# Reordered instruction lists in a graph network over 32 batches on one core

**Trace summary.** The page is one execution under the profiler, slowest core; times in us unless marked ns, Lnnn a source line. Parts: engine busy times, 40 slices in busy tenths (PEclk is TensorE's granted clock), DMA queues, the critical chain, the costliest instruction groups (busy, mean ns, idle before and its releaser), DMA issues.

```text
span 512.0 us, 7535 instructions
## 1 busy us (share of the span) xinstructions
PE 438.6 (86%) x2220; PEld 177.9 (35%) x2220; DVE 401.6 (78%) x696; ACT 298.1 (58%) x633; POOL 203.1 (40%) x905
## 2 busy tenths in 40 slices
PE   0545898958599998999799998999799999999996
PEld 0112333313133433444244432444233444444432
DVE  5999986957698987898798878898788856683453
ACT  2975596444787667675786478566776384014300
POOL 2526473335256127342547036522637041614100
PEclk9875999877899999999999998999989999999999
DMA  8980000335500665045801582064701240043016
GB/s 304 376 351 1 1 1 1 120 126 188 224 2 0 248 209 203 1 175 158 325 0 45 204 326 87 0 231 143 285 1 51 115 165 1 7 180 145 0 57 272
DMA packets 19401, 68.21 MB, mean 133 GB/s; under 512 B 1824, under 2 KB 2464, under 8 KB 19360
## 3 DMA queue, kind: packets, MB, share of 16 engines
q1 hardware_dynamic: 19360, 67.73, 35.3%
HBM read 34.17 MB, written 33.55 MB: 132 GB/s over the span
## 4 chain that ended last, share of the span: by engine, by line
DVE 41%; PE 28%; issue 11%; ACT 9%; POOL 7%; POOLq 2%; DMA 1%; SPq 0%; DVEq 0%
PE ps L430 22%; DVE hl L1023 10%; DVE hl L1032 9%; DVE xs L1048 7%; ACT hl L621 4%; DVE bn L1001 4%; ACT hf L612 3%; PE ps L441 3%; DVE idx L1072 2%; PE pm L474 2%; POOL gat L798 2%; DVE fv L1064 2%; DVE kind L1081 1%; DVE fv L1076 1%; ACT hl L633 1%
## 5 line engine op out<-in xcount | busy, mean ns | idle before, releaser
L430 PE MATMUL ps<-hl,wh 128*128 128x512 f16 x1024 | 312.3, 387 | 41.1 <-DVE hl L1032 19.7
L430 PE MATMUL ps<-hl,wl 128*128 128x512 f16 x512 | 198.1, 387 | 0.0
L430 PEld LDWEIGHTS ps<-hl,wh 128*128 128x128 f16 x1024 | 95.1, 99 | 176.8 <-issue 41.0
L612 ACT ACTIVATE hf<-xs,nbias,rstd 128x1024 f32<-128x1024 f32 x64 | 79.2, 1238 | 61.5 <-POOL nbias L784 56.4
L1023 DVE TENSOR_TENSOR hl<-hf,hl 128x1024 f16<-128x1024 f32 x64 | 77.5, 1214 | 30.5 <-ACT hl L621 30.4
L633 ACT ACTIVATE hl<-ps 128x512 f16<-128x512 f32 x128 | 74.4, 595 | 45.8 <-PE ps L441 45.8
L1032 DVE SCALAR_TENSOR_TENSOR hl<-ps,hl 128x1024 f16<-128x1024 f32 (+1 forms) x73 | 75.9, 1083 | 25.9 <-ACT hl L633 25.9
L1048 DVE SCALAR_TENSOR_TENSOR xs<-ps,sc,xs 128x1024 f32<-128x1024 f32 (+1 forms) x71 | 78.9, 1138 | 8.6 <-PE ps L441 8.5
L430 PEld LDWEIGHTS ps<-hl,wl 128*128 128x128 f16 x512 | 50.9, 99 | 62.9 <-issue 4.3
L1001 DVE BATCH_NORM_STATS2 bn<-xs 128x6 f32<-128x512 f32 x104 | 66.7, 678 | 5.7 <-DMA xs<-x_dram 5.7
L621 ACT ACTIVATE hl<-hf 128x1024 f16<-128x1024 f32 x64 | 67.6, 1056 | 2.0
(11 more groups left out here) (138 smaller groups left out, 444.5 us busy)
## 6 DMA issues: line engine op xcount, KB each, us to landing
xs<-x_dram SPq DMA_DIRECT2D x62, 512.0 KB, 7.6
out_dram<-xs SPq DMA_DIRECT2D x31, 1024.0 KB, 5.1
xs<-x_dram SPq DMA_DIRECT2D x4, 256.0 KB, 3.7
out_dram<-xs SPq DMA_DIRECT2D x4, 256.0 KB, 2.1
wt<-adj_t_dram SPq DMA_DIRECT2D x1, 256.0 KB, 9.5
b1r<-b_row_dram SPq DMA_DIRECT2D x1, 128.0 KB, 9.7
b2r<-b_row_dram SPq DMA_DIRECT2D x1, 128.0 KB, 11.1
cs<-consts_dram SPq DMA_DIRECT2D x1, 84.5 KB, 9.3
```

What stands on the lines that cost most here:

```text
L430: pe.matmul(bank(i, m), w[:, k, o], hl[:, slot, part, k, cols], start=(k == 0 and w is wh and part == 0), stop=False)
L612: act.activation(hf[:, c % NHF], xs[:, n % NX, k], ACT.Relu, bias=nbias[:, n % RB, k:k + 1], scale=rstd[:, n % RB, k:k + 1], accum_out=s_a ...
```

**Old kernel.**

| | before |
|---|---|
| median of 3 runs (lowest, highest) | 518.44 us (513.32, 519.33) |
| the profiled execution, its span | 513.84 us, 512.0 us |
| mean granted clock of TensorE | 0.952 |
| TensorE busy, share of the span | 438.6 us, 86% |
| VectorE busy, share | 401.6 us, 78% |
| ScalarE busy, share | 298.1 us, 58% |
| GpSimd busy, share | 203.1 us, 40% |
| chain that ended last, by engine | VectorE 41%, TensorE 28%, issue 11%, ScalarE 9%, GpSimd 7% |

**Computes.**

```python
h = jnp.maximum(_layernorm(x, axis=-1), 0.0)          # x is (32, 256, 1024) float32
# graph: each batch's 1024 nodes, neighbours by the mean feature of h
fv  = h.mean(axis=1); nf = fv / norm(fv)
sim = nf[:, :, None] * nf[:, None, :]
idx = top_k(sim, 9)[1][..., 1:]
adj = symmetric 0/1 matrix of idx, diagonal 1
# two graph layers, W is the 256 x 256 adj input of the model
g1 = relu((adj / deg) @ (h^T @ W.T + b1))
g2 =      (adj / deg) @ (g1  @ W.T + b2)
out = x + g2^T
```

**Patch.** The lists of ScalarE, VectorE and GpSimd are put in another order. Roots, reciprocals and coefficients stand earlier, and the first batch of the next group gets its h at the end of a group. Group 1 has lists of its own. Batch 11's statistics are taken by ScalarE in place of VectorE, and TensorE computes group 2's means later in group 1.

```diff
--- before.py
+++ after.py
@@ -328,7 +328,7 @@
 
         def on_scalar(n):
 
-            return n == NX - 2 or n >= NX and n == ends(GROUP[n]) - 1
+            return n in (NX - 2, NX - 1) or n >= NX and n == ends(GROUP[n]) - 1
 
         def on_scalar_in(g):
 
@@ -522,10 +522,12 @@
                     for u in us[i:i + 2]:
                         if g > 0 or us.index(u) >= EARLY:
                             main(*u)
+                        if g == 1 and i == 6:
+                            means(2, us.index(u) - i)
                     rows(*us[i:i + 2])
                     if i == (2 if g == 0 else 0):
                         times_q1(g)
-                    if g > 0 and i in (2, 4) and is_group(g + 1):
+                    if g > 1 and i in (2, 4) and is_group(g + 1):
                         means(g + 1, i // 2 - 1)
                 us = units(g, 2) + units(g, 3)
                 main(*us[0])
@@ -642,11 +644,17 @@
                     act.activation(v1[:, g % 2, m], pm_q[:, m], ACT.Relu, bias=b1[:, m:m + 1]
                                    ).then_inc(v1_ready, 1)
 
...
@@ -702,56 +710,84 @@
             make_h(8, 0)
             means_copy(1, 0)
             split_rows(1)
+            root(9)
             means_copy(1, 1)
             make_h(8, 1)
-            root(9)
             scalar_stats(0, 10)
+            root(10)
+            scalar_stats(0, 11)
+            root(11)
             make_h(9, 0)
             make_h(9, 1)
+            round_rows(2)
             class_count(1)
-            split_rows(2)
-            root(10)
+            round_rest(2)
             make_h(10, 0)
-            root(11)
             make_h(10, 1)
 
             for g in range(1, NG):
                 us = units(g, 0) + units(g, 1)
                 to = is_group(g + 1)
-                n = front(g, 0)
-                make_h(n, 0)
-                make_h(n, 1)
-                y_hi(*us[0][1:])
-                y_hi(*us[1][1:])
-                root(FIRST[g] + 8)
-                class_values(g)
-                n = front(g, 1)
-                make_h(n, 0)
-                y_hi(*us[2][1:])
-                y_hi(*us[3][1:])
-                if to:
+                if g == 1:
+                    n = front(g, 0)
+                    y_hi(*us[0][1:])
+                    y_hi(*us[1][1:])
+                    class_values(g)
+                    make_h(n, 0)
+                    y_hi(*us[2][1:])
+                    y_hi(*us[3][1:])
+                    make_h(n, 1)
+                    y_hi(*us[4][1:])
+                    y_hi(*us[5][1:])
+                    root(FIRST[g] + 8)
                     means_copy(g + 1, 0)
-                root(FIRST[g] + 9)
-                make_h(n, 1)
-                y_hi(*us[4][1:])
-                y_hi(*us[5][1:])
-                if to:
+                    n = front(g, 1)
+                    make_h(n, 0)
                     means_copy(g + 1, 1)
-                n = front(g, 2)
-                make_h(n, 0)
-                y_hi(*us[6][1:])
-                y_hi(*us[7][1:])
-                make_h(n, 1)
+                    y_hi(*us[6][1:])
+                    y_hi(*us[7][1:])
+                    root(FIRST[g] + 9)
+                    make_h(n, 1)
+                else:
+                    root(FIRST[g] + 8)
+                    y_hi(*us[0][1:])
+                    y_hi(*us[1][1:])
+                    class_values(g)
+                    n = front(g, 1)
+                    make_h(n, 0)
+                    y_hi(*us[2][1:])
+                    y_hi(*us[3][1:])
+                    if to:
+                        means_copy(g + 1, 0)
+                    root(FIRST[g] + 9)
+                    make_h(n, 1)
+                    y_hi(*us[4][1:])
+                    y_hi(*us[5][1:])
+                    if to:
+                        means_copy(g + 1, 1)
+                    n = front(g, 2)
+                    make_h(n, 0)
+                    y_hi(*us[6][1:])
+                    y_hi(*us[7][1:])
+                    make_h(n, 1)
                 split_rows(2 * g + 1)
+                if g == 1:
+                    n = front(g, 2)
+                    make_h(n, 0)
+                    make_h(n, 1)
                 root(FIRST[g] + 10)
                 scalar_stats(g, FIRST[g] + 11)
+                root(FIRST[g] + 11)
                 n = front(g, 3)
                 make_h(n, 0)
                 if to:
                     class_count(g + 1)
                     split_rows(2 * (g + 1))
                 make_h(n, 1)
-                root(FIRST[g] + 11)
+                if to:
+                    n = front(g + 1, 0)
+                    make_h(n, 0)
+                    make_h(n, 1)
 
         @block.gpsimd
         def _(pool):
@@ -959,19 +995,22 @@
             coefs(8)
             put_u(3)
             late_sums(0)
+            coefs(9)
             for b in batches(1):
                 gather(b)
-            coefs(9)
             plain_q1(1)
             coefs(10)
+            coefs(11)
             class_q1(1)
-            coefs(11)
 
             for g in range(1, NG):
                 first = FIRST[g]
-                coefs(first + 8)
+                if g > 1:
+                    coefs(first + 8)
                 class_sums(g)
                 u_nodes(g)
+                if g == 1:
+                    coefs(first + 8)
                 put_u(first)
                 put_u(first + 1)
                 coefs(first + 9)
@@ -1292,41 +1331,36 @@
             stats(9, 1, (1,))
             rows_w(1)
             mean_var(9)
...
             top_c(1)
+            top_d(1)
             final(*unit(0, 9)[1:])
-            top_d(1)
             h_lo(8, 0)
             final(*unit(0, 10)[1:])
-            root_inverse(9)
             h_lo(8, 1)
+            root_inverse(10)
             final(*unit(0, 11)[1:])
-            stats(11, 0)
+            final(*unit(0, 12)[1:])
+            final(*unit(0, 13)[1:])
             top_sums(1)
             u_sums(1)
+            root_inverse(11)
             top_e(1)
             kinds(1)
-            final(*unit(0, 12)[1:])
+            rows_x(2)
             classes(1)
-            rows_x(2)
-            final(*unit(0, 13)[1:])
             rows_t(2)
             h_lo(9, 0)
             class_counts(1)
             rows_w(2)
-            stats(11, 1)
-            mean_var(11)
-            root_inverse(10)
+            final(*unit(0, 14)[1:])
             class_degrees(1)
             inverse_degrees(1)
-            final(*unit(0, 14)[1:])
+            final(*unit(0, 15)[1:])
             h_lo(9, 1)
-            root_inverse(11)
-            final(*unit(0, 15)[1:])
-            h_lo(10, 0)
-            h_lo(10, 1)
 
             for g in range(1, NG):
                 to, first = is_group(g + 1), FIRST[g]
@@ -1334,39 +1368,68 @@
                 y = [u[1:] for u in us]
 
                 n = front(g, 0)
-                if g > 1:
+                if g == 1:
+                    y_lo(*y[0])
+                    y_lo(*y[1])
+                    h_lo(10, 0)
+                    h_lo(10, 1)
+                    h_lo(n, 0)
+                    y_lo(*y[2])
+                    y_lo(*y[3])
+                    stats(first + 8, 0)
+                    h_lo(n, 1)
+                    stats(first + 8, 1)
+                    mean_var(first + 8)
+                    y_lo(*y[4])
+                    y_lo(*y[5])
+                    root_inverse(first + 8)
+                    stats(first + 9, 0)
+                    stats(first + 9, 1)
+                    mean_var(first + 9)
+                    top_a(g + 1)
+                    top_b(g + 1)
+                    y_lo(*y[6])
+                    y_lo(*y[7])
+                    top_c(g + 1)
+                    top_d(g + 1)
+                    root_inverse(first + 9)
+                    stats(first + 10, 0)
+                    n = front(g, 1)
+                    h_lo(n, 0)
+                else:
                     final(*unit(g - 1, 14)[1:])
                     final(*unit(g - 1, 15)[1:])
...
-                n = front(g, 2)
+                    stats(first + 8, 0)
+                    stats(first + 8, 1)
+                    mean_var(first + 8)
+                    h_lo(n, 0)
+                    h_lo(n, 1)
+                    root_inverse(first + 8)
+                    y_lo(*y[0])
+                    y_lo(*y[1])
+                    stats(first + 9, 0)
+                    n = front(g, 1)
+                    h_lo(n, 0)
+                    y_lo(*y[2])
+                    y_lo(*y[3])
+                    stats(first + 9, 1)
+                    mean_var(first + 9)
+                    stats(first + 10, 0)
+                    root_inverse(first + 9)
+                    h_lo(n, 1)
+                    y_lo(*y[4])
+                    y_lo(*y[5])
+                    if to:
+                        top_a(g + 1)
+                        top_b(g + 1)
+                        top_c(g + 1)
```

(47 more changed lines are left out.)

**Estimate beforehand.** TensorE and VectorE were taken to pace the kernel together, neither full because of short cross-engine chains. 7 us from groups 2 to 6 plus 6 us from the passage, 13 us off 518.4, gave about 505 us; 8 in 10 between 493 and 518.

**Outcome.** The edit saved 4.1% of the run time.

The changed kernel took 495.83 us in the median of four runs (492.84 to 496.53), beside 517.1 us for the kernel before: a ratio of 0.9586, 95% interval 0.9524 to 0.9648. The profiled execution took 492.84 us, with a span of 491.0 us, 21.0 us less than before. These are lines of its page: busy time, TensorE's granted clock in 40 slices (tenths), and the chain that ended last by engine.

A forecast was written before the change was run, and what follows sets the result against it.

The forecast's parts named there:

- the steady groups 2 to 6: Groups 2 to 6: roots, reciprocals and other work moved earlier take 2 us off each, 10 us, counted as 7 us.
- the passage from group 0 to group 1: Between 100 and 140 us, TensorE stands 7.84 and 5.53 us; earlier coefficients for batches 9 to 11 return 6 us.
- that 4.4 us chain: VectorE's reciprocal at 247.88 through GpSimd and ScalarE to its subtraction at 252.25, 4.37 us later; about 3 us empty.
- The discount for TensorE: Groups 2 to 6: TensorE idles only 3.64 us in 40 and 4.13 in 60, so 10 us counts as 7 us.
- the last root of a group: At each group's end: the change has this root done well before the next group needs it; no size given.
- The slower side that was named: Group 2's later means and a root before later groups' first ReLU cost 1.5 us a group: about 527 us.

**Why the prediction was right in its direction and too small in its main term.**

**What was forecast.** 505 us, as 7 us from the steady groups 2 to 6 and 6 us from the passage from group 0 to group 1. The kernel took 495.83 us against 517.1. The time lay in the range of 493 to 518 us, near its lower end, but the gain was 21 us and not 13, and the two terms missed in opposite directions: the steady groups gave 17.3 us, the passage and group 1 together 3.8 us.

**The main cause.** It is the order of ScalarE's and VectorE's lists in the first half of each steady group. Every batch needs its mean and variance, a root, a reciprocal, a bias and then h, and this chain crosses from VectorE to ScalarE, back, to GpSimd and to ScalarE again. From the reciprocal to the subtraction that ends h it takes 4.5 us, before as after. The old VectorE list held 1.26 us of work for that time, so VectorE stood 3.1 us in each of groups 2 to 5, and with it the layer-1 subtractions behind, for whose PSUM banks TensorE waited 2.4 us. The new list holds two layer-1 subtractions and a statistics pass there (3.6 us); VectorE's wait is 0.86 us and TensorE's is gone (figures of group 3). ScalarE's wait for that bias, with the next ReLUs behind it, fell from 2.83 to 1.10 us. VectorE's work in a group is 48.54 us in both; its idle time fell from 7.26 to 3.76 us, which is the whole shortening of group 3, 55.8 to 52.3 us. With the new lists in groups 2 to 7 alone the kernel took 497.13 us, 0.9652 of the kernel before; with everything new but these lists it took 510.67 us, 0.9916.

The Trainium skill, in "PSUM — Partial Sum Buffer", section "Engine vs sequencer instructions", calls the queues of ScalarE, VectorE and GpSimd strict FIFO. The trace agrees: the layer-1 subtractions started at 254.91 us, behind the 3.12 us wait, the subtraction of h and the statistics after it, and TensorE went on at 256.14 us.

**Right: the mechanism of the steady groups.** The forecast picked that 4.4 us chain out of the trace, said that some 3 us of it stood empty, and said that two layer-1 subtractions and a statistics pass would fill it. That is what the trace after shows.

**Wrong: its price.** The step that failed is "I take 2 us off each of groups 2 to 6, 10 us less what TensorE's own queue gives back ... so I count 7 us". Groups 2 to 6 gave 17.3 us. Four things were mis-sized. Groups 2 and 3 became 3.3 and 3.5 us shorter, not 2, since VectorE was the engine that set the pace (TensorE's large matmuls hold 4.6% of the chain that ended last between 221 and 277 us) and several of its waits went together: in group 3 those for h fell from 4.9 to 2.3 us, and the 1.4 us for layer 2's rows went. The discount for TensorE should have been none: its idle time of 3.94 us in a group of 55.8 was near the ceiling of the gain, and 3.0 us of it went (0.90 of 52.3 are left); it had been waiting for VectorE, so its small idle time took nothing off the gain. Groups 4 and 5 had been longer still, 57.5 and 57.3 us, because TensorE came out of the same stall at the low clock; with the stall gone the clock stayed high, which is about 3.3 us of the 17.3. And group 6, counted at 2 us, gave 0.4: the statistics, roots and coefficients of later batches have ended before it, so there was no such gap to fill.

**Named without a price: the last root of a group.** The forecast listed the earlier last root among the moves, with no term of its own. With this root and its reciprocal put back to the ends of the lists, the kernel took 495.58 us, with groups about 0.5 us longer in the trace. Nor is filling any wait a gain: with the old lists in groups 2 to 7 and only one subtraction moved into a 1.4 us wait of VectorE for TensorE, the kernel took 514.04 us, where without that move it took 510.67. The wait then stood behind the subtraction, 1.15 us long. Between that kernel's 514.04 us and the 495.58 us with the root put back lies the order of the first half of the group on ScalarE and VectorE, and the place of two subtractions of h behind it; which of its moves weighs most was not split further.

**Half right: the passage from group 0 to group 1.** 6 us were forecast, and the net worth of groups 0 and 1 was 3.8 us (514.51 to 510.67 us with the steady lists kept old). The passage itself gave 4 to 5 us in most traces, and group 1, where GpSimd's list was left as the change has it, took 2 to 3.4 us back. Putting two outputs of group 0 back behind VectorE's wait for the gathered columns left the time at 496.25 us, so their place is not what helps there; which move does is open.

**The slower side that was named.** It was feared that group 2's later means, and a root ahead of each later group's first ReLU, would hold up VectorE by 1.5 us a group. Group 1 did become longer, by 2.1 us in the profiled execution, but mainly for another reason: GpSimd stood 10.99 us at batch 13's coefficients, whose reciprocal comes late in VectorE's new list for group 1, while the layer-2 sums behind them in GpSimd's list were wanted by TensorE, which waited 8.2 us. The means had a part in it, since VectorE stood 2.14 us for them ahead of that reciprocal. With these coefficients moved behind the sums, and the means left late, the kernel took 491.25 us, 0.9525 of the kernel before, and group 1 was 4.5 us shorter in the trace. The passage ahead of it was 5.6 us longer in the same trace, so group 2's class rows came at 170.17 us, against 171.29 us in the changed kernel and 173.2 to 173.5 us in three other kernels with the changed lists in groups 0 and 1. The root ahead of the first ReLU was not tried alone; no loss from it can be seen in the groups' length.

**What to carry to other kernels.**

When a short chain crosses several engines that each work through a list in order, look at what the list of the pacing engine holds between giving and taking: put enough ready work there to last as long as the chain. (Which work should come first was not tried here.) A low idle share of a second engine limits the gain but is no reason to discount it, if that idle time is spent waiting for the first. After the move, check every list that the chain passes, since an instruction that waits in front of an urgent one stops the urgent one too.

**What the runs showed of the hardware.**

In the kernel before, a TensorE stall of about 2.4 us was followed by the low clock in some groups and not in others, and the length of the stall does not tell them apart: after 2.43 us of idling at 312.00 us and 2.36 us at 369.49 us the granted clock was 0.59 and then 0.56 or 0.55 in the two stretches of 2 us that followed (from 312 and from 370 us), and a pair of matmuls took up to 1.06 us in place of 0.59, while after 2.37 us at 256.14 us it stayed at 1.00. The groups with such a stretch took 57.5 and 57.3 us, those without 55.7 and 55.8. From 316 and from 374 us on, after TensorE had been busy all through the low stretches, the clock was at 1.00 again. The Trainium skill, in "TensorE: Matmul & The Clock Gate", section "What's actually happening", says that the throttled state is the default and that activity lifts it; the traces agree, with that return to 1.00, and with the clock at 1.00 all through groups 2 to 7 of the changed kernel, where those stalls are gone. Kernels with the same lists in group 0 took from 52.8 to 58.4 us for the passage from group 0's rows to group 1's; the 52.8 us were those of the profiled execution of the changed kernel, the fastest of its four runs. TensorE's granted clock between 95 and 100 us was 1.00 in that execution and 0.50 in the three that took 55.3 to 55.4 us; why they differ there is open.
